# A recommendation model on one core: half of a zeroing moved behind the row arithmetic, 24 row fetches moved forward, two top layers moved within a pair of blocks

## The edit

The zeroing of `dots` is cut in two: the half that is written second is zeroed after the first row numbers and addresses are worked out. SyncE fetches 24 of its 92 rows of the very last tile after its second turn of fetches, and the remaining 68 at the end. On VectorE `relu2` of the pair before stands ahead of the copies of the second half of block 2i's products; on TensorE `layer2` stands ahead of those products and `layer3` right behind them.

```diff
-END_SP_ROWS, END_SP_LOADS = 92, (32, 32, 28)
+END_SP_ROWS, EARLY_LOADS, END_SP_LOADS = 92, (24,), (24, 24, 20)
...
             direct_rows(1, 0, "sp_second")
+            direct_rows(TURNS - 1, 2, "sp_early", False, EARLY_LOADS)
             with sp.Fori(1, PAIRS // 2 - 1) as u:
...
             direct_rows(TURNS - 2, 1, "sp_last", True)
-            direct_rows(TURNS - 1, 2, "sp_end", False, END_SP_LOADS)
+            direct_rows(TURNS - 1, 2, "sp_end", False, END_SP_LOADS, sum(EARLY_LOADS))
...
                 products_kept(pd, 2 * i, 0, 0)
                 if not first:
                     relu1(i - 1)
+                    relu2(i - 1)
                 products_kept(pd, 2 * i, 0, 1)
-                if not first:
-                    relu2(i - 1)
...
-            nc.vector.memset(dots[:], 0.0).then_inc(s_dots_zero, 1)
+            nc.vector.memset(dots[:, 0], 0.0).then_inc(s_dots_zero, 1)
             dve.wait_ge(s_index0, 16)
             table_rows(0, 1, 1)
             table_rows(1, 2, 2)
             direct_addresses()
+            nc.vector.memset(dots[:, 1], 0.0).then_inc(s_dots_zero, 1)
             dve.wait_ge(s_square, 16)
             hidden_relu(0)
-            dve.wait_ge(s_dots_zero, 1)
+            dve.wait_ge(s_dots_zero, 2)
...
                     transposes(2 * i + 1, 1, 0, i, False, t_chunks, half, fetched)
+                if not first:
+                    layer2(i - 1, second)
                 products(2 * i, 0, 1, first)
                 if not first:
-                    layer2(i - 1, second)
+                    layer3(i - 1)
                 if last:
                     last_transposes(1)
-                    layer3(i - 1)
                     last_products(0, 0, 0, 4, end=True)
...
                     transposes(2 * i + 1, 1, 1, i, False)
-                    if not first:
-                        layer3(i - 1)
                     transposes(2 * i + 1, 1, 2, i, False)
```

More of the change, by code:

```diff
@@ L78, in dlrm_kernel @@
     assert sum(SP_LOADS) == SP_ROWS and sum(ACT_LOADS) == ACT_ROWS and PAIRS % 2 == 0
-    assert sum(END_SP_LOADS) == END_SP_ROWS and sum(END_ACT_LOADS) == P - END_SP_ROWS
+    assert sum(EARLY_LOADS) + sum(END_SP_LOADS) == END_SP_ROWS and sum(END_ACT_LOADS) == P - END_SP_ROWS
     with ExitStack() as ctx:
@@ L221, in _, with direct_rows @@
                 sp.dma_start(direct_at[:, 0, :], direct_byte[:, 0:1]).then_inc(s_direct_first, 16)
-            def direct_rows(turn, half, name, reuse=False, loads=SP_LOADS):
+            def direct_rows(turn, half, name, reuse=False, loads=SP_LOADS, r0=0):
                 if reuse:
@@ L227, in direct_rows @@
                     sp.nop(nofuse=True)
-                r0 = 0
                 for count in loads:
```

## The computation

```python
h = relu(dense_x @ bw1 + bb1)                        # 13 -> 256
x_bottom = relu(h @ bw2 + bb2)                       # 256 -> 128
sparse_embs = emb_tables[field_idx, sparse_x]        # 26 rows of 128 for each sample
combined = concatenate([x_bottom[:, None, :], sparse_embs], axis=1)
interactions = einsum('bfd,bgd->bfg', combined, combined)
x_final = concatenate([x_bottom, interactions[:, rows, cols]], axis=-1)   # upper triangle, 351 numbers
t = relu(x_final @ tw1 + tb1)                        # -> 128
t = relu(t @ tw2 + tb2)                              # -> 64
return sigmoid(t @ tw3 + tb3)                        # -> 1
```

## The kernel as it stood

| what | before |
|---|---|
| time, median of 3 runs | 525.25 us |
| profiled execution: time / span | 525.04 us / 523.1 us |
| GpSimd gathers | 400, 377.5 us busy, 944 ns each, and 0.30 us before nearly every one (117.8 us in 386 gaps) |
| TensorE busy, mean granted clock | 375.1 us (72%), 0.713 of 2.4 GHz |
| VectorE busy | 283.8 us (54%) |
| load of the first indices | issued at 0.72 us, landed 1.8 us later |
| last row fetch issued by SyncE for the last tile | 501.4 us |
| transpose of that last row-fetched tile | 510.1 us |

### Its profile

One profiled execution on the slowest core, in us unless ns is written; L12 is line 12 of the kernel. 1 busy time (PEld: TensorE's weight loads), 2 busy tenths in 40 slices (PEclk: granted clock), 3 DMA queues, 4 the chain that ended last, 5 costly groups with the idle time before them and its releaser, 6 DMA issues.

```text
span 523.1 us, 10721 instructions
## 1 busy us (share of the span) xinstructions
PE 375.1 (72%) x1888; PEld 315.2 (60%) x1888; DVE 283.8 (54%) x1141; ACT 88.8 (17%) x368; POOL 378.2 (72%) x406
## 2 busy tenths in 40 slices
PE   2667867767876767867767786775777767886775
PEld 1456756656765655756556675665666556675663
DVE  5156454656455366554556555466635556654474
ACT  1111121212111121121111112121111211112123
POOL 5777777777777777777777777777777777777740
PEclk9955766767576786776777776677856777566578
DMA  4222212222222222222222222222222222222210
GB/s 111 54 58 53 59 52 61 53 60 54 59 53 58 55 55 58 54 58 53 59 54 58 54 59 54 58 53 61 54 57 54 57 56 55 58 53 59 53 37 3
DMA packets 19885, 29.06 MB, mean 56 GB/s; under 512 B 10959, under 2 KB 13264, under 8 KB 19793
## 3 DMA queue, kind: packets, MB, share of 16 engines
q0 software_dynamic: 12800, 26.24, 20.1%
q1 hardware_dynamic: 4246, 1.67, 1.4%
q10 hardware_dynamic: 2760, 0.46, 0.5%
HBM read 28.31 MB, written 0.01 MB: 54 GB/s over the span
## 4 chain that ended last, share of the span: by engine, by line
POOL 49%; PE 20%; issue 19%; DMA 7%; DVE 5%; ACT 0%; POOLq 0%
POOL gathered L274 49%; PE p_wide L557 11%; DMA gathered<-in_emb,rows 7%; PE top_bank L611 5%; PE t_bank L542 2%; DVE dots L462 2%; DVE dots L469 2%; PE top_bank L624 0%; PE p_wide L591 0%; DVE dots L491 0%; DVE top L455 0%; PE top_bank L619 0%; DVE vecs L489 0%; PE t_bank L581 0%; DVE top L449 0%
## 5 line engine op out<-in xcount | busy, mean ns | idle before, releaser
L274 POOL DMA_INDIRECT gathered<-in_emb,rows x400 | 377.5, 944 | 124.8 <-issue 117.8
L462 DVE COPY dots<-p_wide 26x56 f32<-26x56 f32 x992 | 242.4, 244 | 218.2 <-PE p_wide L557 205.3
L557 PE MATMUL p_wide<-vecs 128*128 128x104 f32 x992 | 193.4, 375 | 0.6
L557 PEld LDWEIGHTS p_wide<-vecs 128*128 128x128 f32 x992 | 183.4, 285 | 6.0 <-issue 4.0
L542 PE MATMUL t_bank<-ident,gathered 128*128 128x128 f32 x389 | 113.6, 371 | 91.2 <-DMA gathered<-in_emb,rows 90.4
L294 ACT COPY vecs<-t_bank 128x494 f32<-128x494 f32 (+5 forms) x329 | 77.6, 300 | 391.8 <-PE t_bank L542 223.7
L542 PEld LDWEIGHTS t_bank<-ident,gathered 128*128 128x128 f32 x389 | 62.6, 178 | 135.2 <-DMA gathered<-in_emb,rows 121.3
L611 PE MATMUL top_bank<-dots,tw_pair 128*128 128x128 f32 x224 | 39.6, 349 | 2.7 <-DVE dots L469 2.7
L611 PEld LDWEIGHTS top_bank<-dots,tw_pair 128*128 128x128 f32 x224 | 38.9, 268 | 2.9 <-DVE dots L469 2.9
L624 PE MATMUL top_bank<-top,square_sb 128*1 128x128 f32 x32 | 8.6, 365 | 44.7 <-DVE top L455 44.7
L624 PEld LDWEIGHTS top_bank<-top,square_sb 128*1 128x1 f32 x32 | 1.4, 81 | 48.6 <-DVE top L455 48.6
(11 more groups left out here) (31 smaller groups left out, 53.4 us busy)
## 6 DMA issues: line engine op xcount, KB each, us to landing
direct<-in_emb SPq DMA_DIRECT2D x1172, 0.5 KB
direct<-in_emb ACTq DMA_DIRECT2D x876, 0.5 KB
gathered<-in_emb,rows POOLq DMA_INDIRECT x400, 2.9
tw_pair<-in_pair_weights SPq DMA_DIRECT2D x1, 448.0 KB, 4.5
square_sb<-in_square SPq DMA_DIRECT2D x1, 227.5 KB, 3.0
index_sb<-in_index SPq DMA_DIRECT2D x1, 195.0 KB, 3.1
direct_at<-direct_byte SPq DMA_DIRECT2D x9, 0.5 KB, 2.7
first_sb<-in_first SPq DMA_DIRECT2D x1, 117.0 KB
```

Source lines behind the costliest of these rows:

```text
L274: nc.gpsimd.indirect_dma_start(gathered[:, par, k, :], None, table, bass.IndirectOffsetOnAxis(rows[:, b * GATHERS + k:b * GATHERS + k + 1] ...
L462: last = nc.vector.tensor_copy(to, at)
L557: last = nc.tensor.matmul(p_wide[m][:, cols:cols + QUADS * FIELDS], four.rearrange("p j f -> p (j f)"), four[:, :, 1:VECS], start=True, st ...
```

## Forecast, written ahead of the run

GpSimd was taken to set the pace, with 400 gathers 1.25 us apart, so gains lie before the first gather and behind the last products: 525.25 - 0.7 - 0.5 = 524.05, rounded to 524.0 us, range 522.8 to 525.3.

## Timing with the edit

New time over old: 0.9966, so close to no change.

The changed kernel takes 523.3 us (median of 7 runs, 522.62 to 524.09) against 525.25 us before. The ratio is 0.9966, with a 95% interval of 0.9956 to 0.9975: 1.8 us, of which 1.3 to 2.3 are sure. The profiled execution of the changed kernel is its fastest, 522.62 us. The two profiled executions are 2.42 us apart, so some 0.6 us of what their profiles show apart is spread between executions.

The account below looks back on a forecast made before the run.

Parts of the forecast that it names:

- the two main terms: Before the first gather, 0.7 us won by half the zeroing; behind the last products, net 0.5 us won.
- Within 0.3%: Outcome class for the whole kernel's time, given chance 0.58; faster by over 0.3% had 0.35, slower 0.07.
- The start: Before the first gather: half the zeroing ahead of the row numbers saves 0.78 us, counted as 0.7 for every gather.
- The middle: Pairs between: TensorE holds second products back some 2 us; next gathers need only the transposes ahead, so nothing is lost.
- The end: Last pair: layer3 and the last block's products run beneath VectorE's copies; 44 last copies start about 506.15, 0.8 us won.
- The lower clock of the last layer1: Kernel's end: TensorE idles longer ahead of the last layer1; all of it at clock 0.50 costs some 0.3 us.
- The end in sum: Last pair to the end: 0.8 us won by the copies, some 0.3 lost to the clock, net 0.5 us.
- The 24 early fetches change nothing: Row fetches of the very last tile: no gain, as the fetches ended 8.7 us before their transpose.
- The way to the other side: Waiting for relu1 lowers the clock; second products take 3.7 us, end loses 1.2 us more than start wins, about 526.5.

## Looking back

### Why the prediction was right

Forecast were 524.0 us and a range of 522.8 to 525.3; measured were 523.3 us. The direction and the mechanisms of the two main terms held. The sum, 1.2 us, was too small: 1.3 to 2.3 are sure. Which term falls short the timed parts do not settle, as the interval of each holds its forecast; by the medians both were too small, and one that was counted as zero may not be zero. The range, 2.5 us wide, would have held half as great a gain or none, so that it holds says little. Within 0.3% had been called the most probable outcome; measured were 0.34% (0.25 to 0.44).

**Main cause.** Two parts, 0.83 and 0.71 us, make up most of the 1.8 us (ratio 0.9966, 0.9956 to 0.9975): the first gather starts 0.93 us sooner, as half the zeroing no longer stands ahead of its row numbers, and at the end VectorE no longer idles 2.64 us ahead of its 44 last copies. With the cut zeroing alone the kernel took 524.24 us against 525.07; with the new order of relu2, layer2 and layer3 alone 524.36. These two differences make 1.54. With the early row fetches alone it took 524.83, another 0.24 that is not proven. The three add up to 1.78, so there is no sign that the parts disturb each other (each has an interval of about 0.5 us to either side).

**The start: half the zeroing comes off the path to the first gather.** Right in mechanism; by the median slightly small in size. Forecast was 0.7 us. The zeroing went from 1.55 to 0.81 us and started 0.18 us earlier (2.03 instead of 2.21), so the first gather began 0.93 us earlier, at 3.56 instead of 4.49 us. The timed value is 0.83 (0.3 to 1.3).

**The middle: the second products are held back until relu1 and layer2 are done, and nothing is lost.** Right. The gathers keep their spacing of 1.25 us. The new order raised TensorE's mean clock from 0.713 to 0.777 and took its busy time from 375.1 to 357.6 us; with the new order put into the last pair alone the clock was 0.725 and the time 523.21 us (five runs, none above 523.36), against 523.3 with it in all pairs. So a higher clock and a shorter busy time of an engine off the path were worth nothing that the times show.

**The end: VectorE's 44 last copies follow its second copies at once, 0.8 us won.** Right. VectorE's idle time of 2.64 us ahead of them is gone, 1.62 us of waiting ahead of the second copies is new, and from the last pair's first copies to the 44 last ones it is 11.22 us instead of 11.99: 0.77 won. In all five profiles with the new order at the end this stretch is 11.20 to 11.22 us; in the three with the old order it is 11.64, 11.99 and 12.56. There the second products stood in line behind layer1 of the pair before, which took 2.11, 2.52 and 3.09 us in these three, in the same order. With the new order it took 1.84 to 3.03 us and the stretch stayed as it was, since the products now wait for layer2, which waits for relu1, and relu1 stands behind VectorE's first copies, whose length does not change. Against the mean of the old order, 12.06, the gain is 0.85 us. The forecast did not name why the old wait was so long: of the 3.02 us from the end of the second copies to the 44 last ones, 2.04 were the last block's first products at a clock of 0.50, behind 3.83 us in which TensorE had idled. With the new order the same matmuls took 1.04 us at 1.00, beneath VectorE's copies.

**The lower clock of the last layer1, as TensorE idles longer ahead of it: 0.3 us given back.** Right in mechanism, too small against the profile it was read from: the layer took 3.36 us instead of 2.92, 0.44 more. All four profiles with the new order and nothing ahead of the layer have 3.35 or 3.36. With the old order it took 2.34, 2.92 and 3.36 in three profiles, by when the clock fell: it was 0.96 in the microsecond from 516 in the first, 0.93 in the second and 0.50 in the third. So the term is 0 to 1.0 us by the execution that it is read from, 0.49 on average. That the clock is the cause was also shown by keeping TensorE busy with extra matmuls: the clock stayed at 1.00, the layer took 1.73 us, and the kernel 521.95 us, 1.1 us less than the changed kernel by the ratios (0.9945 and 0.9966, of 525 us). The Trainium skill (TensorE: Matmul & The Clock Gate, What's actually happening) puts it that the throttled clock is the default and activity releases the throttle. The windows agree, with 1.00 falling to 0.50 while TensorE idled and 1.00 throughout when it did not.

**The end in sum: 0.5 us.** By the median the term that was off most. The new order alone brought 0.71 us (interval 0.2 to 1.2, which holds the 0.5). The profiles' own terms make 0.77 - 0.44 = 0.33, and against the means of the old order (12.06 and 2.87 us) 0.85 - 0.49 = 0.36. That this is less than the timed 0.71 lies within the interval; what else there may be stays open.

**The 24 early fetches change nothing.** Not shown to be wrong in time, and incomplete in its reason. It was argued from the wait for these rows alone: the last of them was issued 8.7 us before their transpose. But they are fetched beside the gathers that gate the last pair. In four profiles with early fetches the tile that the last pair's first products wait for was transposed 2.56 to 2.85 us after its gather began, in four without 2.99 to 3.20 us. The means, 2.71 and 3.10, are 0.4 us apart, and this tile is on the path. In 484 to 492 us these four have 18 to 20 of SyncE's row fetches, the others 21 to 25. Of the 0.4 us, 0.24 (fetches alone: 0.9994, 0.9985 to 1.0003) and 0.14 us (whole change against the change without them) showed in the time, both within the noise. That the fewer fetches beside them let the gathers land sooner fits these counts and is not shown.

**The way to the other side: the clock falls in the wait for relu1, and the second products run at 0.50.** It did not happen. TensorE waited 2.06 us for relu1, the clock stayed at 1.00 and the products took 2.03 us.

### What to carry to other kernels

Where one engine sets the pace from its first instruction to its last, look for gains ahead of the first and behind the last, and price them from the waits there: by the medians both did here what the rows said to within 0.2 us, with intervals of some 0.5 us to either side. Here the reordering that removed an idle stretch on VectorE made one on TensorE; where that happens and a dependent chain of matmuls follows, the clock there is a term of the sum. Judge work that nothing waits for also by what it shares a resource with.

### What the runs showed that was not expected

Keeping TensorE busy for 6.9 us with matmuls that nobody reads made the kernel 1.1 us faster, though they ran 0.9 us past the moment when the layer could have begun. Queued right behind them, the layer's 14 rows took 1.73 us, less than the 2.34 us of the best profile without them. And early row fetches, more than 400 us ahead of their use, went with gathers that landed 0.4 us sooner at the end. The mean clock over the whole says nothing of the stretch that counts: it was 0.712 to 0.777 in the eight profiles, and the last pair's first products, which are on the path, took 3.51 to 3.58 us in seven of them, at a clock of 0.50 or 0.51.
